# A Mamba-and-experts layer: the branch for long memory moved ahead of half the projections, and the routing woven into the other half

**Profiler page.** One profiled execution on the slowest core, in us unless ns is written; L12 is line 12 of the kernel. 1 busy time (PEld: TensorE's weight loads), 2 busy tenths in 40 slices (PEclk: granted clock), 3 DMA queues, 4 the chain that ended last, 5 costly groups with the idle time before them and its releaser, 6 DMA issues.

```text
span 412.8 us, 6889 instructions
## 1 busy us (share of the span) xinstructions
PE 322.8 (78%) x1769; PEld 245.8 (60%) x1770; DVE 252.5 (61%) x815; ACT 143.3 (35%) x310; POOL 170.1 (41%) x224
## 2 busy tenths in 40 slices
PE   1999999766999889954999898989898989970000
PEld 1454434544766555533888898989898988960000
DVE  1033899566677777764575576666665765742671
ACT  3144892124222212410233232323232323323773
POOL 3000000023777777771143433334342533442882
PEclk9999999899699995875799999999999999995555
DMA  8402000340111161132111212121111112107642
GB/s 232 94 0 104 0 1 0 116 168 19 48 45 44 48 185 45 53 103 58 33 52 52 62 46 64 47 57 53 51 46 56 55 51 59 51 11 226 178 131 76
DMA packets 40690, 29.10 MB, mean 71 GB/s; under 512 B 5692, under 2 KB 38215, under 8 KB 40544
## 3 DMA queue, kind: packets, MB, share of 16 engines
q1 hardware_dynamic: 36320, 20.46, 17.8%
q0 software_dynamic: 4352, 8.43, 6.2%
HBM read 17.82 MB, written 11.58 MB: 71 GB/s over the span
## 4 chain that ended last, share of the span: by engine, by line
PE 61%; DVE 12%; POOL 10%; issue 8%; ACT 4%; DMA 3%; DVEq 1%; SPq 1%; POOLq 0%; ACTq 0%
PE ps L911 14%; PE ps L725 11%; POOL xs_rows L491 7%; PE ps L904 6%; PE ps L884 6%; PE ps L886 6%; PE ps L885 6%; PE ps L878 3%; PE ps L835 2%; PE ps L853 2%; PE ps L852 2%; DMA alog<-in_L_attn_A_log_dram 1%; PE ps L810 1%; POOL rstd L497 1%; DVE bst L1134 1%
## 5 line engine op out<-in xcount | busy, mean ns | idle before, releaser
L515 POOL DMA_INDIRECT y_rows<-scratch x72 | 70.4, 978 | 112.4 <-ACT scratch L663 111.5
L491 POOL DMA_INDIRECT xs_rows<-x1k,slot x64 | 62.2, 973 | 27.9 <-issue 18.6
L911 PE MATMUL ps<-y_all,scratch 128*128 (+1 forms) x432 | 67.3, 292 | 0.0
L1290 DVE COPY scratch<-ps 128x256 f32<-128x256 f32 x72 | 30.6, 425 | 56.7 <-PE ps L904 56.7
L911 PEld LDWEIGHTS ps<-y_all,scratch 128*128 128x128 f32 (+1 forms) x432 | 54.2, 192 | 9.3
L658 ACT ACTIVATE scratch<-ps 128x352 f32<-128x352 f32 x72 | 33.4, 465 | 60.8 <-PE ps L886 60.8
L884 PE MATMUL ps<-w13l,xgT 128*128 x146 | 54.0, 370 | 0.0
L725 PE MATMUL ps<-xT,wk 128*128 128x512 f32 x96 | 46.0, 630 | 4.2 <-DVE xT L934 4.2
L886 PE MATMUL ps<-w13h,xgT 128*128 x146 | 47.8, 328 | 0.0
L885 PE MATMUL ps<-w13h,xgT 128*128 x146 | 47.7, 327 | 0.0
L663 ACT COPY scratch<-ps 128x128 f32<-128x128 f32 x72 | 19.2, 266 | 58.9 <-PE ps L911 58.9
(11 more groups left out here) (176 smaller groups left out, 504.1 us busy)
## 6 DMA issues: line engine op xcount, KB each, us to landing
scratch<-xs_rows SPq DMA_DIRECT2D x74, 64.5 KB, 1.8
y_all<-y_rows SPq DMA_DIRECT2D x16, 256.0 KB, 3.6
scratch<-in_L_ffn_w_dram SPq DMA_DIRECT2D x2, 1408.0 KB, 7.9
xin_all<-in_L_attn_x_dram SPq DMA_DIRECT2D x4, 512.0 KB, 7.5
out_dram<-y_all SPq DMA_DIRECT2D x8, 256.0 KB, 2.2
y_rows<-scratch POOLq DMA_INDIRECT x72
t_wide<-bc_rows SPq DMA_DIRECT2D x1, 1024.0 KB, 4.6
xs_rows<-x1k,slot POOLq DMA_INDIRECT x64, 2.4
```

The source lines that it names most:

```text
L491: g.indirect_dma_start(xs_rows, bass.IndirectOffsetOnAxis(ap=slot[:, n, k, j:j + 1].bitcast(U32), axis=0), x1k[:, k, n * TPB + j], None).t ...
L515: g.indirect_dma_start(y_rows, bass.IndirectOffsetOnAxis(ap=xg[:, k, DM:ROW].bitcast(U32), axis=0), yo[:, k % 4], None, bounds_check=K * T ...
L911: last = t.matmul(ps[:, 4 + (k - 1) % 2, 0:DM], ehT[0:w, c], w2s[0:w, ds(was, 1), c, :].rearrange("p a n -> p (a n)"), start=(c == 0), sto ...
```

**Starting point.**

- time, median of 3: 417.59 us (409.87 to 418.44)
- profiled execution: 414.53 us, span 412.8 us
- TensorE matmul busy: 322.8 us (78%)
- VectorE busy: 252.5 us (61%)
- ScalarE busy: 143.3 us (35%)
- GpSimd busy: 170.1 us (41%)
- chain that ended last: PE 61%, DVE 12%, POOL 10%, issue 8%

**Computes.**

```python
x_and_res = x @ W_in                       # 128 -> 256 + 256
xi = silu(causal_conv3(xi))
B, C, delta = ...                          # from xi @ W_x; delta = softplus(. @ W_delta + b)
dA_cs = exp(reverse_cumsum(delta * A, shifted))
xs = cumsum(delta * B * xi * dA_cs) / (dA_cs + 1e-12)
y = (sum_n xs * C + xi * D) * silu(res)
x1 = layernorm(x + y @ W_out)
logits = x1 @ gate_w.T                     # 8 experts, softmax, best two
out = sum over best two of w * swiglu_e(x1) + swiglu_shared(x1)
return layernorm(x1 + out)
```

**Change tried.** The branch (`if_live`) comes behind four projected blocks, and gets a second arm, `usual`, with an order of its own on TensorE, VectorE and ScalarE. It holds the other four blocks, the tail's scan and the whole second stage; the general arm keeps the former order. Blocks are routed as `ROUTE` has them, those with a tail last, and only their mix waits for `y_final`. The first norm goes from VectorE to ScalarE (scale and shift), with the shift computed on VectorE (`mean_shift`). On GpSimd the inverse deviation of block m+2 stands behind all eight scatters of block m instead of the first four. The transposed x1 lies in `y_all` for every block; the matmul results of the second stage are in other banks. `tail_gain`, `tail_input`, `tail_scan`, `tail_sum` and `tail_add` are the pieces of the tail that stood in one row before.

```diff
+ROUTE = ORDER[BATCH:] + ORDER[:BATCH]
...
-        def if_live(engine, ops, flag, general):
+        def if_live(engine, ops, flag, general, usual):
             with engine.If(flag > 0):
                 general()
                 ops.nop()
             with engine.Else():
+                usual()
                 ops.nop()
...
GpSimd
-            for n in range(NBLK):
-                pool.wait_ge(slot_ready, n + 1)
+            for m, n in enumerate(ROUTE):
+                pool.wait_ge(slot_ready, m + 1)
                 for j in range(TPB):
                     scatter_x(n, 0, j)
-                if n + 2 < NBLK:
-                    inverse_deviation(n + 2)
-                pool.wait_ge(x1_copied, n + 1)
+                pool.wait_ge(x1_copied, m + 1)
                 for j in range(TPB):
                     scatter_x(n, 1, j)
+                if m + 2 < NBLK:
+                    inverse_deviation(m + 2)
...
ScalarE
+            def layer_norm(m):
+                n = ROUTE[m]
+                act.wait_ge(rstd_ready, m + 1)
+                act.wait_ge(shift_ready, m + 1)
+                for j in range(TPB):
+                    last = s.activation(x1k[:, 0, n * TPB + j, 0:DM], acc[:, n * TPB + j], ACT.Identity,
+                                        bias=shift[:, m % 2, j:j + 1], scale=rstd[:, m % 2, j:j + 1])
+                last.then_inc(x1_ready, 1)
...
+            def usual():
...
+                silu(5, 0)
+                layer_norm(1)
+                silu(5, 1)
+                keep_x1T(1)
+                copy_x1(1)
+                silu(5, 2)
+                silu(5, 3)
...
TensorE
-            project(3, 3)
-            project(4, 3)
+            project(2, U1 + RES, 3)
+            project(3, U0, 3)
             pe.wait_ge(live_ready, 1)
...
-            for i in range(5, NBLK):
-                project(i, 4)
+            project(3, U1 + RES, 3)
             pe.wait_ge(flags_ready, 1)
...
+            def mix(m):
+                n, bank = ROUTE[m], MIX[m % 2]
+                if m < NBLK - BATCH:
+                    pe.wait_ge(y_ready, DC * (m + BATCH + 1))
+                else:
+                    pe.wait_ge(y_final, 1)
...
+            def usual():
+                mix(0)
+                project(4, U0 + U1, 4)
+                turn_x1(0)
+                mix(1)
+                gate(0)
+                project(4, RES, 4)
+                project(5, U0, 4)
+                ranks(0)
+                project(5, U1, 4)
+                turn_x1(1)
+                mix(2)
+                gate(1)
...
VectorE
-            def layer_norm(n):
-                dve.wait_ge(rstd_ready, n + 1)
-                dve.wait_ge(var_ready, n + 1)
-                for j in range(TPB):
-                    last = v.tensor_scalar(x1k[:, 0, n * TPB + j, 0:DM], acc[:, n * TPB + j],
-                                           bag[:, n % 2, j, 0:1], rstd[:, n % 2, j:j + 1], ALU.subtract, ALU.mult)
-                last.then_inc(x1_ready, 1)
+            def mean_shift(m):
+                dve.wait_ge(rstd_ready, m + 1)
+                dve.wait_ge(var_ready, m + 1)
+                v.scalar_tensor_tensor(out=shift[:, m % 2], in0=bag[:, m % 2, :, 0], scalar=-1.0, in1=rstd[:, m % 2],
+                                       op0=ALU.mult, op1=ALU.mult).then_inc(shift_ready, 1)
...
+            def usual():
+                v.nop().then_inc(x1k_free, 1)
+                usual = Steps(dve, usual_step)
+                residual(usual, 0)
+                tail_input(usual, 0)
+                mean_shift(0)
+                tail_input(usual, 1)
+                residual(usual, 1)
+                top_two(usual, 0)
+                mean_shift(1)
+                gated_skip(4)
+                slots(usual, 0)
+                tail_gain(usual)
+                residual(usual, 2)
+                top_two(usual, 1)
+                mean_shift(2)
+                gated_skip(5)
+                slots(usual, 1)
+                tail_scan(usual)
...
+                residual(usual, 6)
+                top_two(usual, 5)
+                mean_shift(6)
+                shared_gated(2)
+                slots(usual, 5)
...
+                slots(usual, 7)
+                tile_tables(usual)
+                shared_acc(4)
+                shared_acc(5)
+                low_part(2)
+                low_part(3)
+                shared_gated(6)
+                shared_acc(6)
+                low_part(4)
+                low_part(5)
+                shared_gated(7)
+                low_part(6)
+                low_part(7)
+                shared_acc(7)
```

More of the change, by code:

```diff
@@ L554, in keep_xT, with silu @@
                 s.copy(xT_block(TURNS[i]), ps[:, 4 + i % 4]).then_inc(xT_odd, 1)
+            def silu(i, j):
+                cols = slice(ORDER[i] * BLK, (ORDER[i] + 1) * BLK)
+                unit = i * 2 * DC + j
+                act.wait_ge(ug_sum, unit + 1)
+                last = s.activation((u_all, y_all)[j // DC][:, j % DC, cols], ps[:, unit % 3], ACT.Silu)
+                if i < BATCH and j >= DC:
+                    last = s.activation(t_gate[:, j - DC, i], ps[:, unit % 3, BLK - TL:BLK], ACT.Silu)
+                last.then_inc(ug_ready, 1)
             def silus(i):
-                cols = slice(ORDER[i] * BLK, (ORDER[i] + 1) * BLK)
                 for j in range(2 * DC):
[L559 to L564, removed]
+                    silu(i, j)
             keep_xT(1)
@@ L647, in _, with shared_silu, normalise_x1, general @@
-            high_part(E - 1)
+            def shared_silu(m):
+                act.wait_ge(sh_sum, m * 3 + 1)
+                act.wait_ge(sh_h, m * 2)
+                s.activation(sgate[:, 0], ps[:, 0], ACT.Silu).then_inc(sh_silu, 1)
+                act.wait_ge(sh_sum, m * 3 + 2)
+                s.activation(sgate[0:SHR, 1], ps[SHR:P, 1], ACT.Silu).then_inc(sh_silu, 1)
+            def normalise_x1(m):
+                layer_norm(m)
+                copy_x1(m)
+                keep_x1T(m)
+            def general():
+                for i in range(4, NBLK):
+                    silus(i)
+                general_scan()
+                act.wait_ge(y_final, 1)
+                for m in range(NBLK):
+                    normalise_x1(m)
+                    if m >= 1:
+                        high_part(m - 1)
+                    shared_silu(m)
+                high_part(E - 1)
@@ new lines, in usual @@
+            def usual():
+                silu(4, 0)
+                layer_norm(0)
+                silu(4, 1)
+                keep_x1T(0)
+                copy_x1(0)
+                silu(4, 2)
+                silu(4, 3)
+                act.wait_ge(t_za_ready, 1)
+                s.activation(t_decay, t_decay, ACT.Exp, scale=A_UNIT).then_inc(t_decay_ready, 1)
+                silu(5, 0)
[5 more added lines that the diff above has]
+                silu(5, 3)
+                silu(6, 0)
+                layer_norm(2)
+                silu(6, 1)
+                keep_x1T(2)
+                copy_x1(2)
+                silu(6, 2)
+                silu(6, 3)
+                act.wait_ge(t_zr_ready, 1)
+                s.activation(t_gain, t_gain, ACT.Sigmoid, bias=epst[:, 1:2], scale=A_UNIT).then_inc(t_gain_ready, 1)
+                silu(7, 0)
+                layer_norm(3)
+                silu(7, 1)
+                keep_x1T(3)
+                copy_x1(3)
+                silu(7, 2)
+                silu(7, 3)
+                shared_silu(0)
+                normalise_x1(4)
+                shared_silu(1)
+                normalise_x1(5)
+                shared_silu(2)
+                shared_silu(3)
+                normalise_x1(6)
+                shared_silu(4)
+                high_part(0)
+                high_part(1)
+                normalise_x1(7)
+                shared_silu(5)
+                for e in range(2, E):
+                    high_part(e)
+                shared_silu(6)
+                shared_silu(7)
@@ L648, in _ @@
+            if_live(act, s, flag, general, usual)
             act.wait_ge(top_ready, 1)
@@ L801, in general @@
                         chunk(q, b, q * BATCH + b)
-            if_live(pe, t, flag, general)
-            pe.wait_ge(y_final, 1)
-            def mix(n):
+            def mix(m):
[4 more added lines that the diff above has]
+                    pe.wait_ge(y_final, 1)
+                if m >= 2:
+                    pe.wait_ge(res_ready, m - 1)
                 for j in range(TPB):
@@ L809, in mix, with turn_x1 @@
                     for c in range(DC):
-                        last = t.matmul(ps[:, n % 2, j * P:(j + 1) * P], y_all[:, c, tokens],
+                        last = t.matmul(ps[:, bank, j * P:(j + 1) * P], y_all[:, c, tokens],
                                         wout[:, c], start=(c == 0), stop=(c == DC - 1))
                 last.then_inc(mix_sum, 1)
[L814 to L817, removed]
+            def turn_x1(m):
+                pe.wait_ge(x1_ready, m + 1)
```

(211 more changed lines are left out.)

187 lines of the change are left out of this document (63 added, 124 removed).

**Predicted.** GpSimd's scatters were taken as the first limit and VectorE's list as the second; the experts' first load comes about 11 us earlier, so 417.6 - 11 = 406 us, with 394 to 416 us holding it 8 times in 10.

**After the run.** New time over old: 1.0271, so slower.

The changed kernel takes 425.68 us (423.68 to 431.84, 4 runs), the kernel before 415.81 us in the same comparison. The ratio is 1.0271 with a 95% interval from 1.0207 to 1.0336: slower by 2.7%. Every ratio here compares the fast runs of both kernels alone, so it can differ from the quotient of the two medians, which hold slower runs too. The profiled execution took 423.68 us, its span is 421.9 us instead of 412.8 us.

A forecast was written before the change was run, and what follows sets the result against it.

The forecast's parts named there:

- The first mix: On TensorE, with the branch behind block 3: mix begins at an estimated 50 us, where it had started at 77.84 us.
- the first scatter: On GpSimd: the first scatter starts near 69 us, not 98.81 us, so 30 us are gained.
- GpSimd's new waits: GpSimd idles in six blocks while VectorE does shift, gated skip and slots: 2.7 us each, 16 us together.
- the sum: Whole kernel: 417.6 us less 11 us for the earlier experts' first load, expert and final stages unchanged, gives 406 us.
- the 14 us: On VectorE before the change, from its tables at 177.19 us to the experts' first load at 191.42 us: 14 us needed.
- The term for GpSimd's idle time: On GpSimd: 30 us gained at the first scatter, 16 us given back idling, so scatters end near 174 us, 14 us earlier.
- The term for the end: VectorE behind slots(7) at 164 us: tables, four accumulations, six low parts, some 17 us; experts' load near 180 us.
- The way to the other side: Three engines' fixed orders cost each block 3 us more than allowed: eight blocks lose 24 us, time 419 us or more.

**Why the prediction was wrong.**

The prediction was 406 us, with a branch that comes 28 us earlier and 11 us of it kept. Measured were 425.68 us, 2.7% slower.

**What was right.** The first mix (expected near 50 us, measured 49.22) and the first scatter (69 expected, 67.72 measured) came as worked out. GpSimd's new waits came by the mechanism that was expected: a block's slots stand on VectorE behind the next block's shift, and that behind a deviation that GpSimd computes after all scatters. In the six blocks that the prediction meant, these waits measured 2.3 to 3.5 us each and 16.3 us together, where it had put 2.7 and 16 us.

**The step that failed: TensorE's work stood in no term of the sum.** The sum took GpSimd's scatters and VectorE's list as the two limits, because GpSimd never waited in the second stage before. But TensorE was the busiest engine there, 92.15 of 110.50 us, and the chain of waits that ended last left GpSimd in the fourth of the eight blocks: what the experts' first load of rows (at 191.42 us, the start of the expert stage) waited for was TensorE's last output product (to 188.26 us) and VectorE's work behind it. Of the 14 us that the prediction took as VectorE's own need at the end, 6.01 us were a wait for that product.

The change puts four of the eight projections, 32.5 us of TensorE, behind the branch that it moves forward by 28.5 us. So the head start was spent on TensorE's own work: 32.85 us more of it in the stage, and with the idle time of before the stage would have ended 4.4 us later, not 11 us earlier. The projections had been dense where they stood (48 of their 64 matmuls in 20.82 us, some 27.8 us for all by that pace), so even unslowed there was nothing to win from moving them but the 18.35 us in which TensorE idled in the old stage. The new order has 28.40 us of idle time in place of that. This is the main cause of the outcome: 32.85 us more work of TensorE use up the 28.5 us of earlier start, and 10.05 us more of waits come on top, so the stage ends 14.4 us later; 3.8 us of that are hidden, since the experts' first matmul waited 5.05 us for its rows before and 1.25 us after.

The runs show that both parts count. The experts' first load was forecast near 180 us and came at 201.37 us. With the deviation put back between the scatters and the end of the shared expert's work put in another order it came at 190.05 us, and the kernel took 411.90 us, level with the kernel before (ratio 0.9978, 0.9936 to 1.0021): these 11.3 us hung on the order, and without them the change still gains nothing. With the second half of the shared expert's output product left out as well, which took 23.8 us off TensorE's busy time, the load came at 181.92 us, near the forecast, and the kernel took 405.34 us; the kernel before with the same half left out took 412.78 us, no different from its 415.70 us with it (ratio 0.9983, 0.9918 to 1.0047). So another 8.1 us hang on TensorE's load, in the woven order only. Which part of these 8.1 us is TensorE's work itself, and which the waits of others for that product, stays open: TensorE's idle time grew from 14.9 to 29.2 us. Each of these starts is read from one profiled execution.

**The term for GpSimd's idle time left something out.** The scatters were to end near 174 us, and the last one started at 183.03 us, for they took 115.3 us from the first to the last, not the 88 us of before and 16 us. What no term held is a wait of 5.33 us for the last block's slots, one of 0.97 us for the statistics of a norm, and scatters that took 68.5 us instead of 62.2 us. The last slots, put at 164 us, came at 173.48 us; from slots to slots it was 15.2 us, against 11.1 us before. Over the first blocks the wait for the inverse deviation made it so: with the deviation back between the scatters the step fell there from 15.5 to 12.8 us. Over the last four it stayed near 15 us, with TensorE busy for 88% of the time, and fell to 13.1 us when half of the shared expert's output product was left out too.

**The term for the end was too small.** VectorE's list behind the last slots was taken as 17 us of its own work. To the last accumulation it measured 29.1 us, for TensorE and VectorE waited for each other there: VectorE's tables of the experts' tiles kept a result bank from TensorE for 4.5 us, and three blocks' output and two blocks' hidden products followed one by one. Another order of the same instructions brought it to 20.5 us; TensorE was busy for 19.46 of 20.40 us there.

**The way to the other side was named, and weighed too low.** The prediction gave three microseconds a block more than it allowed, and 419 us or more, as the strongest way to be wrong. It is what came in the sum, 21.4 us at the experts' first load where it had named 24 us, but not in its even form: 9.5 us had gathered by the last slots and 11.9 us came behind them.

**What to carry to other kernels.**

Before moving work behind a point that comes earlier, add up each engine's busy time behind that point: the stage can't end before the new start plus the busiest engine's work at the pace that it has there, and only the idle time that this engine had is to be won. An engine that never waits need not be the one that sets the end: here GpSimd never paused in its scatters, and a chain over TensorE ended some 1.5 us later than they. Follow the chain of waits to the point that the next stage waits for. When several engines get a fixed woven order, look for rings in it (here norm, deviation, scatter, slots) and for the list behind the last block, where nothing is left to fill the waits.

**What the runs showed of the hardware.**

**Scatters stretch while VectorE runs long instructions.** A scatter holds GpSimd for 0.96 us in nearly all rows. Six that began while VectorE ran one of the tail's long instructions, now woven among the scatters, took 1.75 to 2.94 us; all 64 together took 68.5 us instead of 62.2 us. GpSimd and VectorE in the kernel after:

```profile
83.03 2.94 POOL L495 DMA_INDIRECT xs_rows<-x1k,slot  x1 [2.41 <-DVE slot L1337]
86.27 2.13 POOL L495 DMA_INDIRECT xs_rows<-x1k,slot  x1 [0.30 <-issue]
88.70 0.96 POOL L495 DMA_INDIRECT xs_rows<-x1k,slot  x1 [0.30 <-issue]
```

```profile
82.83 2.29 DVE L1158 TENSOR_TENSOR_SCAN scratch<-scratch 128x1024 f32<-128x1024 f32 x1
...
85.34 2.29 DVE L1158 TENSOR_TENSOR_SCAN scratch<-scratch 128x1024 f32<-128x1024 f32 x1
```

The two long scatters end 0.85 and 0.77 us behind the end of the scan that ran when they began, and the next one, with no scan beside it, takes 0.96 us again. The Trainium skill's page GPSIMD Engine Reference, section Specifications, says that GpSimd's interfaces to SBUF are shared with VectorE, with contention when VectorE's instruction has two inputs there, one of the two cases that it names; the trace agrees, for the scan reads two inputs there and the scatter beside it takes up to 2.94 us. One of the six, of 1.84 us, began beside an instruction with a single input tile (a TENSOR_SCALAR of 1.23 us); why that one stretched, these runs don't show.

**The same matmuls behind the same wait ran at another clock in another order.** With each block's slots put ahead of the next block's shift on VectorE, and nothing else changed, the 70 matmul instructions behind the last slots ran at a mean granted clock of 0.66 instead of 0.81, that is, for more of the time at 1.2 and less at 2.4 GHz, and took 27.27 instead of 21.42 us. In both kernels the clock had fallen (0.50 in the 6 us behind) after TensorE had stood idle for 4.6 us during the tables; in this one it stayed down through the next hidden product, which took 5.49 instead of 4.12 us, and fell again twice. That the last slots came 5.1 us earlier does not do it by itself: with the deviation put back between the scatters they came 5.8 us earlier, and the clock behind them was 0.81 as in the changed kernel. Why it did not recover, these runs don't show.
